# Early fusion block: 64-row scores in two banks, products without use in the last pairs, first weights split early, positions ahead of the first rows

### What is the reference?

```python
h = patches(x) @ W + b + pos_emb                  # 16 patch tokens per image
h = concatenate([h, txt], axis=1)                 # 48 tokens
X = layernorm(h)
q, k, v = rope(X @ Wq + bq), rope(X @ Wk + bk), X @ Wv + bv      # 12 heads of 16
h = h + softmax(causal(q k^T / sqrt(16))) v @ Wo + bo
x = layernorm(h)
probs = softmax(x @ gate_w.T)                     # 8 experts, the best 2, capacity 480
z = rms_norm(2 * buf) * norm_w[e]                 # buf: the rows routed to expert e
y = buf + (silu(g) * u) @ w2[e].T                 # g, u = z @ w13[e].T
h = h + sum over 2 experts of weight * y
```

### Which lines change?

**Scores.** q by k is cut into 64 partitions: a product now has two heads and 96 columns, and the two halves of the partitions write two different banks. So there are 12 products a pair in place of 6, each with a quarter of the array. The heads in the banks change their order (`ORDER`), the block-diagonal keys are half as wide, and POOL's first fill of them with them. The masks are four products of 288 columns. The turns of probabilities and attention use 112 partitions in place of 128, and so 112 columns.

**Products without use.** In pair 13, pair 14 and behind, `stay_warm` is called at 11 places, 30 products in all.

**First weights.** ScalarE rounds them at the ends of pairs 3 and 7, VectorE subtracts inside `assign` of the groups 0 and 1, in pairs 5 and 9, between the positions and the wait for the ratio.

**The end of the last pairs.** TensorE runs `positions(4)` ahead of `turn_first`. VectorE moves `late_z` of the tiles 10 and 11 into `assign_slots(4)` and `residual(10)` ahead of `late_place(3)`. POOL takes the powers of tiles 10 and 11 ahead of tile 9's scatter.

```diff
+WIDE = HALF + S
-ORDER = [0, 2, 4, 6, 1, 3, 5, 7, 8, 10, 9, 11]
+ORDER = [0, 2, 1, 3, 8, 10, 4, 6, 5, 7, 9, 11]
-        kbd = keys[:, 0:4 * 4 * GTOK].rearrange("p (a b j k) -> p a b j k", a=2, b=2, j=4)
+        kbd = keys[:, 0:4 * 2 * GTOK].rearrange("p (a b j k) -> p a b j k", a=2, b=2, j=2)
...
-                for lo in (0, HALF):
-                    pe.matmul(bank[lo:lo + HALF, 0, :].rearrange("p (g c) -> p g c", g=2)[:, :, 0:4 * S],
-                              identb_sb[:, lo:lo + HALF], causal.to_broadcast([P, 8, S]), start=True, stop=False)
-                for lo in (0, HALF):
-                    pe.matmul(bank[lo:lo + HALF, 1, 0:4 * S],
-                              identb_sb[:, lo:lo + HALF], causal.to_broadcast([P, 4, S]), start=True, stop=False)
+                for r in range(2):
+                    for lo in (0, HALF):
+                        at64 = r * HALF
+                        pe.matmul(bank[lo:lo + HALF, r, 0:6 * S], identb_sb[at64:at64 + HALF, at64:at64 + HALF],
+                                  causal[at64:at64 + HALF].to_broadcast([HALF, 6, S]), start=True, stop=False)
                 for n in range(3):
-                    c0 = (n % 2) * 256
                     for two in range(2):
-                        lo, cols = two * HALF, slice(at + two * S, at + (two + 1) * S)
-                        mm = pe.matmul(bank[lo:lo + S, n // 2, c0:c0 + 4 * S], qT[:, g, n, cols],
-                                       kbd[:, g, n // 2, :, cols], start=False, stop=(n >= 1))
+                        for r in range(2):
+                            lo, at64, cols = two * HALF, r * HALF, slice(at + two * S, at + (two + 1) * S)
+                            mm = pe.matmul(bank[lo:lo + S, r, 2 * n * S:2 * (n + 1) * S], qT[at64:at64 + HALF, g, n, cols],
+                                           kbd[at64:at64 + HALF, g, n // 2, :, cols], start=False, stop=(n == 2))
...
-                    mm = pe.transpose(sc[j % 2][:, p // 3, (p % 3) * P:(p % 3 + 1) * P],
-                                      pr[:, j % 2, 2 * p:2 * p + 2, :].rearrange("p a b -> p (a b)"), ident_sb[:, :])
+                    mm = pe.transpose(sc[j % 2][:, p // 3, (p % 3) * WIDE:(p % 3 + 1) * WIDE],
+                                      pr[0:WIDE, j % 2, 2 * p:2 * p + 2, :].rearrange("p a b -> p (a b)"),
+                                      ident_sb[0:WIDE, 0:WIDE])
...
+                if j == NPAIR - 2:
+                    stay_warm(4, b7)
                 if back:
                     values(j - 1)
...
+                if j == NPAIR - 3:
+                    stay_warm(3, sc[(j - 1) % 2][:, 0, :])
+                if j == NPAIR - 2:
+                    stay_warm(2, b7)
                 if back:
                     turn_attention(j - 1)
...
+                if j == NPAIR - 2:
+                    stay_warm(3, b7)
                 if t is not None:
                     project(t)
...
             turn_probs(z)
+            stay_warm(2, b7)
             values(a)
             positions(3, b4)
             values(z, b7)
+            stay_warm(2, sc[0][:, 0, :])
             turn_attention(a)
+            stay_warm(2, sc[1][:, 0, :])
             project(NT - 2)
             turn_attention(z, b7)
+            stay_warm(2, sc[1][:, 0, :])
             project(NT - 1, b7)
+            stay_warm(6, sc[1][:, 0, :])
+            positions(4, sc[0][:, 0, :])
             pe.wait_ge(s_posr, 4)
             turn_first()
-            positions(4, sc[0][:, 0, :])
             place_late()
+            stay_warm(4, sc[1][:, 1, :])
...
-                if j in (11, 12):
-                    split_high(0, j - 11)
+                if j in (GP - 1, 2 * GP - 1):
+                    split_high(0, j // GP)
...
                                        pos[:, 0:n, :].unsqueeze(2).to_broadcast([P, n, 2, E]), ALU.mult))
+                if b == 4:
+                    late_z(NT - 2)
...
                 link(dve.tensor_tensor(slotf[:, 2 * q:2 * (q + n)], over[:, 0:2 * n], base[:, 0:2 * n], ALU.add))
+                if b == 4:
+                    late_z(NT - 1)
...
+                if b < 2:
+                    split_rest(0, b)
                 dve.wait_ge(s_ratio, b + 1)
...
                 finish_slots(3)
+                residual(NT - 2)
                 dve.wait_ge(s_number, 16)
                 late_place(3)
-                residual(NT - 2)
                 residual(NT - 1, b7)
                 pick(4)
-                late_z(NT - 2)
-                late_z(NT - 1)
                 assign_slots(4, sc[0][:, 0, :])
...
-                if j in (12, 13):
-                    split_rest(0, j - 12)
...
-            pool.memset(keys[:, 0:4 * 4 * GTOK], 0.0).then_inc(s_kzero, 1)
+            pool.memset(keys[:, 0:4 * 2 * GTOK], 0.0).then_inc(s_kzero, 1)
...
-            scatter(NT - 3)
             power2(NT - 2)
             power2(NT - 1)
+            scatter(NT - 3)
             scatter(NT - 2)
```

More of the change, by code:

```diff
@@ L178, in build @@
         zn = blank[0:CR, o0 + 2 * CC * D:o0 + 2 * CC * D + CC * 2 * P].rearrange("p (c d) -> p c d", c=CC)
-        keys = sb("keys", [P, max(4 * 4 * GTOK, E * CC * ROW)])
-        kbd = keys[:, 0:4 * 4 * GTOK].rearrange("p (a b j k) -> p a b j k", a=2, b=2, j=4)
+        keys = sb("keys", [P, max(4 * 2 * GTOK, E * CC * ROW)])
+        kbd = keys[:, 0:4 * 2 * GTOK].rearrange("p (a b j k) -> p a b j k", a=2, b=2, j=2)
         zs = keys[0:CR, 0:E * CC * ROW].rearrange("p (e c r) -> p e c r", e=E, c=CC)
@@ L208, in build @@
         pr = sb("pr", [P, 2, HEADS, HALF])
-        pT = sb("pT", [P, 2, HEADS // 2, P])
+        pT = sb("pT", [P, 2, HEADS // 2, WIDE])
         rden = sb("rden", [P, HEADS])
@@ L490, in values @@
                         lo = two * HALF
-                        mm = pe.matmul(b6[lo:lo + HALF, p * w:(p + 1) * w], pT[:, j % 2, p, lo:lo + HALF],
+                        hi = min(lo + HALF, WIDE)
+                        mm = pe.matmul(b6[lo:hi, p * w:(p + 1) * w], pT[:, j % 2, p, lo:hi],
                                        vbd[:, j % 2, two, p, :, :].rearrange("p a b -> p (a b)"), start=True, stop=True)
@@ L496, in turn_attention @@
                 pe.wait_ge(s_att, j + 1)
[L497 to L498 removed]
+                pe.transpose(b6[:, 0:WIDE], att[0:WIDE, j % 2, 0:D0], ident_sb[0:WIDE, 0:WIDE])
+                pe.transpose(b6[0:D1, P:P + WIDE], att[0:WIDE, j % 2, D0:D], ident_sb[0:WIDE, 0:WIDE]).then_inc(s_ot, 1)
             def project(t, b6=b6):
@@ L963, in shift @@
                     dve.wait_ge(s_exp, j)
-                both = sc[j % 2][:, :, :].rearrange("p a c -> p (a c)")
-                three = both[:, 0:768].rearrange("p (g c) -> p g c", c=256)[:, :, 0:4 * S]
-                four = three.rearrange("p g (h k) -> p g h k", k=S)
-                dve.tensor_reduce(mx[:, :].rearrange("p (g h) -> p g h", g=3), four, AX.X, ALU.max).then_inc(s_mx, 1)
+                four = sc[j % 2][:, :, 0:6 * S].rearrange("p g (h k) -> p g h k", k=S)
+                dve.tensor_reduce(mx[:, :].rearrange("p (g h) -> p g h", g=2), four, AX.X, ALU.max).then_inc(s_mx, 1)
                 dve.wait_ge(s_mx, j + 1)
-                dve.tensor_tensor(sm[:, :].rearrange("p (g h k) -> p g h k", g=3, k=S), four,
-                                  mx[:, :].rearrange("p (g h) -> p g h", g=3).unsqueeze(3).to_broadcast([P, 3, 4, S]),
+                dve.tensor_tensor(sm[:, :].rearrange("p (g h k) -> p g h k", g=2, k=S), four,
+                                  mx[:, :].rearrange("p (g h) -> p g h", g=2).unsqueeze(3).to_broadcast([P, 2, 6, S]),
                                   ALU.subtract).then_inc(s_sh, 1)
@@ L974, in divide @@
                 dve.wait_ge(s_pv, j + 1)
-                o4 = b6[:, 0:HEADS * (HD + 1)].rearrange("p (h d) -> p h d", h=HEADS)
-                dve.reciprocal(rden[:, :], o4[:, :, HD]).then_inc(s_den, 1)
+                o4 = b6[0:WIDE, 0:HEADS * (HD + 1)].rearrange("p (h d) -> p h d", h=HEADS)
+                dve.reciprocal(rden[0:WIDE, :], o4[:, :, HD]).then_inc(s_den, 1)
                 dve.wait_ge(s_den, j + 1)
```

12 lines of the change are left out of this document (5 added, 7 removed).

### What does the profiler show before the change?

The page is one execution under the profiler, slowest core; times in us unless marked ns, Lnnn a source line. Parts: engine busy times, 40 slices in busy tenths (PEclk is TensorE's granted clock), DMA queues, the critical chain, the costliest instruction groups (busy, mean ns, idle before and its releaser), DMA issues.

```text
span 281.1 us, 5231 instructions
## 1 busy us (share of the span) xinstructions
PE 255.0 (91%) x1855; PEld 202.2 (72%) x1855; DVE 174.4 (62%) x529; ACT 128.4 (46%) x340; POOL 125.5 (45%) x134
## 2 busy tenths in 40 slices
PE   6789989999999999879899999999999999999920
PEld 2456766766676677657675888989898989899920
DVE  7775358977778677874674667465656665563310
ACT  0234274667566758755105437162534445451300
POOL 9462224432663266445335017180808172736380
PEclk9999999999999999995579999999999999999995
DMA  7950199200001210134201787776777667522231
GB/s 227 369 161 2 41 238 416 109 0 17 33 30 37 95 33 29 36 100 148 56 29 40 174 209 143 164 147 165 151 155 154 167 142 152 108 26 25 31 39 13
DMA packets 24490, 31.01 MB, mean 110 GB/s; under 512 B 3149, under 2 KB 21521, under 8 KB 24336
## 3 DMA queue, kind: packets, MB, share of 16 engines
q1 hardware_dynamic: 16928, 20.77, 27.2%
q0 software_dynamic: 5904, 8.48, 14.5%
q10 hardware_dynamic: 1632, 1.42, 1.7%
HBM read 20.34 MB, written 10.08 MB: 108 GB/s over the span
## 4 chain that ended last, share of the span: by engine, by line
PE 73%; DVE 11%; issue 4%; ACT 3%; POOL 3%; DMA 3%; ACTq 1%; SPq 0%; POOLq 0%; DVEq 0%
PE bank L684 12%; PE scores L669 4%; PE scores L668 4%; PE scores L676 4%; PE scores L672 4%; PE scores L675 4%; PE scores L465 4%; PE bank L491 4%; PE bank L421 4%; PE scores L472 4%; PE bank L443 3%; PE bank L422 3%; PE bank L503 3%; PE bank L653 2%; DMA keys<-slots 2%
## 5 line engine op out<-in xcount | busy, mean ns | idle before, releaser
L1375 POOL DMA_INDIRECT out_rows<-blank,tok x32 | 55.1, 1721 | 64.3 <-DVE blank L1249 57.3
L883 ACT ACTIVATE blank<-scores 128x480 f32<-128x480 f32 (+1 forms) x33 | 18.3, 559 | 60.1 <-PE scores L676 60.1
L1260 DVE TENSOR_TENSOR blank<-blank,scores 128x480 f32<-128x480 f32 (+1 forms) x33 | 21.0, 639 | 29.4 <-ACT blank L883 29.4
L1322 POOL DMA_INDIRECT slots<-rows,slot x24 | 24.3, 1012 | 30.7 <-DVE rows L1129 12.6
L684 PE MATMUL bank<-w_sb,blank 128*120 128x192 f32 x224 | 37.7, 326 | 0.0
L684 PEld LDWEIGHTS bank<-w_sb,blank 128*120 128x120 f32 x224 | 36.2, 183 | 0.1
L668 PE MATMUL scores<-z0h,wah 128*128 128x480 f32 x64 | 25.4, 397 | 0.0
L675 PE MATMUL scores<-z,wbh 128*128 128x480 f32 x64 | 24.3, 379 | 0.3 <-DVE z L1245 0.3
L669 PE MATMUL scores<-z0h,wal 128*128 128x480 f32 x64 | 24.4, 381 | 0.0
L672 PE MATMUL scores<-z0l,wah 128*128 128x480 f32 x64 | 24.3, 380 | 0.0
L676 PE MATMUL scores<-z,wbl 128*128 128x480 f32 x64 | 24.2, 379 | 0.0
(11 more groups left out here) (188 smaller groups left out, 540.0 us busy)
## 6 DMA issues: line engine op xcount, KB each, us to landing
early<-in_w SPq DMA_DIRECT2D x8, 512.0 KB, 4.6
early<-in_w SPq DMA_DIRECT2D x16, 256.0 KB, 5.7
w_sb<-in_w SPq DMA_DIRECT2D x8, 384.0 KB, 3.8
slots<-blank POOLq DMA_DIRECT2D x1, 3030.0 KB
keys<-slots SPq DMA_DIRECT2D x8, 378.8 KB, 5.1
early<-in_patches SPq DMA_DIRECT2D x1, 1152.0 KB, 10.1
h_all<-in_hinit SPq DMA_DIRECT2D x1, 864.0 KB, 11.7
tokw_all<-in_tokw ACTq DMA_DIRECT2D x1, 576.0 KB, 4.1
```

Of the source, the lines that this page charges most:

```text
L1322: pool.indirect_dma_start(out=slots, out_offset=bass.IndirectOffsetOnAxis(ap=slot[:, 2 * t + k:2 * t + k + 1], axis=0), in_=rows[:, t, :], ...
L1375: pool.indirect_dma_start(out=out, out_offset=bass.IndirectOffsetOnAxis(ap=tok[:, e, c:c + 1], axis=0), in_=yw[:, c, :], in_offset=None, b ...
```

### How long did it take before?

| | us |
|---|---|
| median of 3 runs | 283.68 |
| runs | 282.03, 283.68, 283.74 |
| profiled execution | 282.91 |
| its span, first to last instruction | 281.1 |
| busy in the span: TensorE | 255.0 (91%) |
| VectorE | 174.4 (62%) |
| ScalarE | 128.4 (46%) |
| POOL | 125.5 (45%) |

### What was predicted before the run?

TensorE's chain bounds most pairs, VectorE the routing ones, and TensorE runs at half clock in the last pairs. Gains 5.0 + 0.3 + 0.6 + 4.4 = 10.3 us give 272.6, 273.5 against the median; range 270.5 to 276.

### What happened to the run time?

The kernel now needs 3.3% less time.

The changed kernel takes 273.03 us (median of 4 runs, 271.93 to 274.03), the kernel before 282.86 us beside it (4 runs, 281.88 to 283.74). The ratio is 0.9668, 95% interval 0.9633 to 0.9703: 3.3% faster. The forecast was 273.5 us. The profiled execution took 272.29 us, its span is 270.4 us. That the total lies so near is partly luck: the terms up to pair 14 were 1.5 us too low, that of the last pairs 0.9 us too high.

The account below looks back on a forecast made before the run.

Parts of the forecast that it names:

- the terms up to pair 14: Pairs before pair 14: 5.0 us from ten TensorE pairs, 0.3 from pairs 1, 5 and 9, 0.6 from pair 13.
- Scores: Pairs 0 to 13: shorter products 0.30, masks 0.12, turns 0.08 us; together 0.50 a pair, bounds -0.23 and 0.69.
- Where it counts: Ten pairs where TensorE is the chain gain 0.50 us each, 5.0; pairs 1, 5 and 9 gain 0.1 each.
- First weights: Pair 13 loses subtraction L995, 0.77 us, less 0.3 for three products without use, plus 0.1 of scores: 0.6 gained.
- Last pairs: From pair 14's start: clock holds, slots written at 24.8 us for 29.2, so the kernel gains 4.4 us.
- Nothing queues behind a new wait: Last pairs: the 30 added products without use are queue time only.
- Unoverlapped row halves: Rival in the scores: row halves don't overlap, ten pairs keep 0.8 for 5.0 us; 278.5 us, chance 0.16.
- The falling clock in the last pairs: Rival: the clock falls again there, first rows' turn and placement end 3.5 us later; 281.3 us, chance 0.12.
- The early fall: Rival: clock falls in pair 9 behind a longer TensorE wait, stays low until pair 13; costs 19 us, 292, chance 0.05.

Follow-up runs that it names:

- split_as_before: Changed kernel with ScalarE's roundings and VectorE's subtractions of the first weights back at pairs 11 to 13; 275.62 us, ratio 0.9729.
- rest_without_scores: Kernel before with moved split, products without use and new order of the last pairs, but old scores and 128-row turns; 282.33 us, ratio 0.9995.
- rest_filled: Old-scores kernel with the other parts, plus products without use in TensorE's first-rows wait and POOL's last two powers ahead of scaling; 279.87 us, ratio 0.9928.
- wait_filled: Changed kernel with three more products without use ahead of the last positions and six between them and the first rows' turn; 272.93 us, ratio 0.9644.
- filled_powers_first: Changed kernel with nine more products without use around the last positions and POOL's last two powers ahead of the first rows' scaling; 271.34 us, ratio 0.9618.
- halves_in_turn: Changed kernel with all six score products of one partition half, then those of the other; 273.64 us, ratio 0.9685.
- powers_first: Changed kernel with POOL's powers of tiles 10 and 11 ahead of its wait for the first rows' DMA; 273.97 us, ratio 0.9687.
- positions_behind: Changed kernel with TensorE's positions of tiles 10 and 11 back behind the turn of the first rows; 275.05 us, ratio 0.9711.

### Why was the prediction right, and where not?

**Scores: mechanism right, size wrong.** The term was 0.50 a pair with bounds of -0.23 and 0.69; the chain shows 0.69, the upper bound. Masks (0.12 predicted and measured) and turns (0.08, and 0.09) were right. The products were sized at 0.67 us and take 0.49: I carried over 28 ns a record from the values, but here the columns alone account for the time, 24 x 80 ns / 4 = 0.48. In the records of the trace (pair 8) four start within 10 ns of each other, and the next four 82 ns after them. That loads set the price of the values (34 ns a record) isn't borne out either: half of these loads shrank from 64 to 48 columns, and the 0.82 us stayed. By the Trainium skill (TensorEngine Tiling (Array Packing), Instruction Overhead), as an estimate of 60 cycles one record behind the other, the 24 would take 0.60; the trace has 20 ns a record on the mean and starts 2 to 4 ns apart within a four, so that overhead is not paid one behind the other by records in different quarters of the array. The four 64x64 tiles that the Trainium skill lists on the same page (Available Configurations) agree with the 0.49.

**Where it counts: too even.** The ten pairs were to give 5.0 and give 5.5 together, but only five of them (2, 7, 8, 11, 12) give 0.70 to 0.72. Pairs 3 and 4 give 0.36 and 0.08: there the chain of waits now runs through VectorE and POOL, whose rotated q is late (TensorE waits 0.26 us at L434 in pair 4). Pairs 6 and 10 give 0.44, because the wait for ScalarE's copy of attention ahead of the projection grew from 0.46 to 0.73 us. At 0.69 each the ten would have given 6.9, so a size too small and a count too large nearly cancelled, which is luck. The routing pairs 1, 5 and 9 give 0.8 for 0.3: in pair 9 the shift starts 1.24 us into the pair for 1.46, and what follows it is 0.13 shorter. All in all 6.3 for 5.3.

**First weights: the sum of pair 13 was low.** Predicted 0.6, measured 1.10. I charged 0.3 for three products without use ahead of the turn of attention. Attention is divided while they run, and they cost nothing that shows: pair 13 takes 5.04 us, pair 9 without them 5.02. split_as_before gives the term alone: 1.12 in pair 13, and 1.15 behind. With the old scores it is less: in rest_without_scores pair 13 takes 5.58 us for 5.37 of pair 9, as the three products end later behind the division there.

**Last pairs: 4.4 predicted, 3.5 measured (161.53 - 158.06).** Up to the slots each step came as told or a little earlier, counted from pair 14: tile 9's projection at 6.07 (6.5), tile 11's done at 15.0 (15.95), one-hot sums at 17.0 (17.8), scaled rows at 19.0 (19.4), tile 10's late row at 19.75 (20.2) directly behind its power, slots written at 24.2 (24.8; before 29.2). So the slots' path gained 5.0, more than the 4.4. The step that failed is "TensorE's turn of the first rows, then behind positions, starts at 19.5 and takes 2.0", and with it "Nothing queues behind a new wait". The turn starts at 19.0 and takes 3.67, and with it TensorE's path gained 29.74 - 26.75 = 2.99 and not 4, so that it, not the slots, now sets the end; the 0.5 us wait of the earlier trace rows vanished, which makes 3.5. My own sum contained the wait in front of it: tile 11's projection done at 15.95, six products without use (1.3), the turn at 19.5. I asked whether the clock holds through the pairs, which it did, and not whether it holds behind a wait that the sum itself created. rest_filled, wait_filled and filled_powers_first show that the turn takes 2.0 when this wait is filled; halves_in_turn shows that the clock can also hold without that.

**The rivals.** Unoverlapped row halves are refuted by 0.49. The falling clock in the last pairs happened in a mild form, some 3 us long and behind the pairs, not in them. The early fall was told for pair 9, where the clock held in every profile; it occurs elsewhere, from pair 1, in some executions, and costs 2.4 us, not 19.

**The parts together.** Scores alone gain 6, the rest alone nothing, both 9.8: beside the scores the rest is worth some 3 us (276.24 to 273.03). The parts share one thing, the date of the first rows (POOL) against TensorE's arrival: with the old scores in pairs 14 and 15 the first rows come 19.23 us behind pair 14, with the new ones 16.90, so TensorE's wait is 1.21 for 2.16 us and the low clock behind it lasts about 3 us, not 7. Of these 2.33 us, 1.2 are there at the power of tile 9 already (9.53 for 8.33). The rest comes behind tile 8's last scatter: from its start to the issue of the first rows' DMA 3.7 us pass in both kernels with the old scores and the new order, 2.4 to 2.5 in all other profiles. Why that landing takes longer there no run shows, so the reason that the rest fails without the scores is open in this part.

### What carries over to other kernels?

When work without use holds TensorE's clock through a stretch, look for the wait at the end of that stretch: the time gained in front becomes a wait there, and the clock may fall right behind it, so the wait has to be filled too, or what it waits for brought forward. Products of 96 columns that use a quarter of the array each and alternate over all four quarters cost their columns divided by four here, 20 ns a record on the mean; with one half of the partitions behind the other it was 30 ns. Parts of a change that end at one meeting of two engines need not add up, so test them in pairs before calling one of them worthless.

### What was not expected of the hardware?

**An early fall of the clock.** In pair 1 TensorE waits for ScalarE's copy of the turned probabilities, 0.55 us before and 1.12 with the shorter scores. In three of the eleven profiles with the new scores (powers_first, split_as_before, positions_behind) the granted clock falls behind it, in none of the three with the old. The same stretches, first of powers_first, then of the changed kernel:

```profile
28.00:34.50 6.50, 5.56 (x61) 4.79 (x61) 2.20 (x6) 1.26 (x7) 1.56 (x4) 1.00 0.20 40
34.50:41.00 6.50, 5.86 (x68) 4.48 (x68) 3.18 (x12) 4.54 (x15) 1.66 (x2) 0.53 0.93 240
```

```profile
28.00:34.50 6.50, 5.57 (x61) 4.80 (x61) 2.21 (x6) 1.28 (x7) 1.56 (x4) 1.00 0.19 40
34.50:41.00 6.50, 5.43 (x103) 3.99 (x103) 3.73 (x13) 5.42 (x19) 1.66 (x2) 1.00 0.96 231
```

Ahead of the wait TensorE's work in the two is alike to 0.01 us, and yet one falls and the other doesn't. One thing goes with it: how soon the clock first rose. The ten products without use at the very start take 3.67, 3.68 and 3.81 us in the three profiles that fall, and 4.07 to 4.45 in the eight others. In powers_first and in the changed kernel:

```profile
1.18 3.81 PE L404 MATMUL bank<-idle_sb 128*128 128x512 bf16 x10 [1.18 <-DVE idle_sb L911]
```

```profile
1.18 4.25 PE L404 MATMUL bank<-idle_sb 128*128 128x512 bf16 x10 [1.18 <-DVE idle_sb L911]
```

That one decides the other was not tested. The fall costs 2.4 us (93.78 - 91.43 from pair 0 to 14). Products without use in the wait of pair 1 were not tried.

**VectorE stops while POOL scales.** L1105 in the changed kernel takes 1.43 us, where the same operation takes 0.15 in powers_first; it begins 0.06 us behind POOL's L1376 and ends with it. In wait_filled the one-hot sums do the same (1.47 for 0.17). In the kernel before, VectorE's copy at 6.75 us (L909) takes 1.83 us and ends with POOL's fill of `blank` (L1327, 5.88 to 8.51 us), which stands behind the fill of the keys. In the changed kernel the fill of the keys is shorter, that of `blank` is over at 5.95 us, and the copy takes 0.23. By the Trainium skill (SBUF — State Buffer, "SBUF: two separate sides") VectorE and GpSimd share a port pair under an exclusive lock, held for the whole instruction; an operation with two SBUF inputs is among those that take it, and so is a float32 copy from SBUF to SBUF. The traces agree with that in these three places, but not beside POOL's power: in the changed kernel tile 9's sums and L1105 take 0.17 and 0.15 us at 120.98 and 121.06 us, in the middle of the power from 120.67 to 121.39. The other way round the power does wait: in the kernel before it takes 1.64 us for 0.72 at 114.83 us, beside VectorE's subtraction L995 (114.67 to 115.88). So not every operation of POOL shuts VectorE out, and what makes the difference is open. The stop of L1105 in the changed kernel costs nothing, as the late row waits for the power until 132.09 anyway; in wait_filled it is on the path.
